# A routed two-layer expert MLP with rotation on one core: transposes as DMAs of ready-split halves, and GpSimd issuing the weight loads

## The chip, the cores and the metric

The kernel runs on one core of a Trainium2 chip. The metric is device microseconds of one execution, as a median of several runs. Engines are named as the profile does: PE is TensorE (PEld its weight loads), DVE is VectorE, ACT is ScalarE, POOL is GpSimd, SP is SyncE; PEq, ACTq, SPq and so on are their queues.

## The reference

```python
h = gelu(einsum('bsh,bhi->bsi', x, Wi[expert_idx]) + bi[expert_idx])   # exact Gelu
o = einsum('bsi,bih->bsh', h, Wo[expert_idx]) + bo[expert_idx]
r = o + x
y = (r - mean(r)) * rsqrt(var(r) + 1e-12) * gamma[expert_idx] + beta[expert_idx]
# then a rotation by two angles per batch, on each group of four columns
out = [x0*ct + x1*st, -x0*st + x1*ct, x2*cp + x3*sp, -x2*sp + x3*cp]
```

x is [128 batches, 128 tokens, 512], f32. Each batch picks one of 8 experts; Wi is [8, 512, 2048], Wo [8, 2048, 512]. The batches fall on the experts, in the order in which they are worked, as 15, 20, 15, 20, 15, 14, 14 and 15.

## The kernel before, in words

At the start the kernel sorts the batches by expert and writes small tables (`tab`): a **slot** is one batch in that order, 128 of them, and a **rank** is one expert in the order of use. Matmuls are done in f32 quality from fp16 halves: each operand is scaled by a power of two and split into a high half and a low half (value minus high), and every product takes three passes (low x high, high x low, high x high).

A slot on TensorE is a first product F (four banks of 512 hidden columns; a bank is one group of 4 x 3 matmuls of 128x512 into `z_ps`, L852) and a second product G (four groups of 12 into one bank `o_ps`, L868). Both need their left operand transposed: x as `xT16`, the hidden rows as `hT16`. Before, TensorE does that in f32, four 128x128 transposes into PSUM for a bank of hidden rows (L829) and four for x (L899). Then ScalarE copies the PSUM to fp16, which is the high half (`hi_group`, L473; `hi_x`, L459), and VectorE subtracts that from the PSUM, which is the low half (`lo_group`, L649; `lo_x`, L644).

Between the products, VectorE scales `z_ps` and adds the bias (`z_bank`, L639), ScalarE takes the Gelu (L479) and multiplies by the power of two (L481). After G, VectorE adds x (`residual`, L657, L659), normalises (`normalise`, L666 to L678) and rotates (L689 to L697); ScalarE stores the slot (L503) and loads x two slots ahead (L427).

GpSimd prepares the next rank's weights while the slots of the present one run: it sums the squares of each matrix (L393, L395, folded at L337), takes a power of two from that, and splits the quarters into fp16 halves (L343 to L345). A quarter is 1 MB, staged in one of two buffers, and each is loaded twice, so 16 loads a rank; SyncE issues them (L266) when GpSimd has raised `s_unstage`.

All is written for each engine by hand, in a fixed order with semaphores; there is no scheduler. The order on TensorE in `iteration(s)` is G(s-2) group 3, F(s) banks 0 to 2, transposes of slot s-1, F(s) bank 3, transposes of s-1 and of x(s+1), then the first three groups of G(s-1) with transposes between. One iteration of each engine's loop reads its slot's buffers and ranks from `tab` with `value_load` (a TENSOR_LOAD into a register). VectorE does, in iteration s: residual and normalise of slot s-2, low halves of s-1, the banks of s, the rotation of s-2.

## Time and profile before

| what | value |
|---|---|
| runs | 3105.28 us median of 3 (3103.02 to 3105.97) |
| profiled execution, span on the core | 3101.1 us |
| TensorE busy | 2969.8 us, 96% |
| VectorE, ScalarE, GpSimd busy | 2178.0, 1238.7, 1370.3 us (70%, 40%, 44%) |
| chain that ended last, by engine | PE 73%, DVE 17%, issue 6% |
| moved by DMA | 208.05 MB, 67 GB/s in mean |

The profiled execution's own time is not among the runs; its span is 4.2 us below their median, which is the time that lies around the span. Busy shares are averages over the whole span. GpSimd's 1370 us lie in seven stretches with idle time between them, so each engine has to be read twice: with GpSimd at work, and without.

### The profile page before, as it was taken

Reading aid. Unit: us, or ns where it says so; the run is one execution under the profiler, and the core shown is the slowest. Engines: PE = TensorE matmul, PEld = TensorE weight load, DVE = VectorE, ACT = ScalarE, POOL = GpSimd, SP = SyncE. Lnnn points to the kernel's source line nnn. Section 1 sums busy time; section 2 is a strip of 40 time slices with the busy share of each in tenths; the row PEclk is TensorE's granted clock in tenths of the full one; section 3 lists DMA queues with packets and bytes.
Section 4 is the critical chain, followed back from the end, with each engine's and each line's share of the span. In section 5 each row is a group of like instructions: output and inputs, shape, how many; then the busy total and the mean of one; then the engine's idle time right before and its main releaser. Section 6 shows DMA issues by size and latency. Waiting matters only on the chain.

```text
span 3101.1 us, 63167 instructions
## 1 busy us (share of the span) xinstructions
PE 2969.8 (96%) x14866; PEld 1506.3 (49%) x14867; DVE 2178.0 (70%) x5183; ACT 1238.7 (40%) x2073; POOL 1370.3 (44%) x1482
## 2 busy tenths in 40 slices
PE   3799999999999999999999999999999999999998
PEld 1344454455554455454455454554445454455554
DVE  4677776776677776677767767767776777676666
ACT  3433344334344334433443443443344344344342
POOL 4877307960007970477400377506871577300000
PEclk9999999999999999999999999999999999999999
DMA  5212112310012310322100312103220312100000
GB/s 194 68 61 99 42 71 78 118 61 20 27 71 75 121 62 20 115 76 90 47 27 20 112 68 101 48 24 128 102 75 27 125 61 93 50 20 24 24 20 18
DMA packets 82402, 208.05 MB, mean 67 GB/s; under 512 B 6976, under 2 KB 7104, under 8 KB 73664
## 3 DMA queue, kind: packets, MB, share of 16 engines
q1 hardware_dynamic: 45504, 140.59, 13.0%
q10 hardware_dynamic: 36864, 67.13, 6.6%
q14 instruction: 27, 0.22, 0.0%
q8 instruction: 7, 0.11, 0.0%
HBM read 174.13 MB, written 33.55 MB: 67 GB/s over the span
## 4 chain that ended last, share of the span: by engine, by line
PE 73%; DVE 17%; issue 6%; DVEq 2%; POOL 2%; ACT 0%; DMA 0%; ACTq 0%; SPq 0%; POOLq 0%
PE o_ps L868 37%; PE z_ps L852 30%; PE hT_ps L829 5%; DVE hid L639 2%; DVE y L692 2%; DVE hT L649 1%; DVE xbuf L677 1%; DVE turned L689 1%; DVE xbuf L666 1%; PE xT_ps L899 1%; DVE ln L674 1%; DVE ln L667 1%; DVE ln L676 1%; DVE xT L644 1%; DVE y L696 1%
## 5 line engine op out<-in xcount | busy, mean ns | idle before, releaser
L868 PE MATMUL o_ps<-wo,hT 128*128 x6144 | 1391.5, 379 | 55.5 <-DVE hT L649 50.6
L852 PE MATMUL z_ps<-wi,xT 128*128 x6096 | 1361.0, 380 | 8.3 <-DVE hid L639 5.5
L868 PEld LDWEIGHTS o_ps<-wo,hT 128*128 128x128 f16 x6144 | 600.7, 98 | 711.6 <-issue 83.8
L852 PEld LDWEIGHTS z_ps<-wi,xT 128*128 128x128 f16 x6096 | 597.3, 98 | 707.1 <-issue 31.6
L473 ACT ACTIVATE hT<-hT_ps 128x512 f16<-128x512 f32 x512 | 305.4, 597 | 1084.3 <-PE hT_ps L829 1084.3
L393 POOL TENSOR_TENSOR wi<-staged 128x512 f32<-128x512 f32 x112 | 124.3, 1110 | 941.8 <-DMA staged<-in_L_cond_Wi 935.2
L649 DVE TENSOR_TENSOR hT<-hT_ps,hT 128x512 f16<-128x512 f32 x512 | 350.9, 686 | 148.0 <-ACT hT L473 131.5
L639 DVE SCALAR_TENSOR_TENSOR hid<-z_ps,tok,bi_all 128x512 f32<-128x512 f32 x512 | 378.8, 740 | 0.0
L481 ACT ACTIVATE hid<-hid,tok 128x512 f32<-128x512 f32 x512 | 369.5, 722 | 16.6
L657 DVE TENSOR_SCALAR ln<-inv,ex 128x1 f32 (+1 forms) x128 | 27.4, 214 | 466.5 <-PE o_ps L868 466.5
L479 ACT ACTIVATE hid<-hid 128x512 f32<-128x512 f32 x512 | 320.7, 626 | 76.9 <-DVE hid L639 62.8
L829 PE MATMUL hT_ps<-ident,hid 128*128 128x128 f32 x2048 | 307.6, 273 | 9.4 <-ACT hid L481 9.4
L829 PEld LDWEIGHTS hT_ps<-ident,hid 128*128 128x128 f32 x2048 | 255.9, 141 | 108.5 <-ACT hid L481 9.8
L453 ACT ACTIVATE xs<-xbuf,tok 128x512 f32 (+1 forms) x128 | 92.4, 722 | 305.1 <-DVE tok L617 305.1
L446 ACT ACTIVATE xs<-xbuf 128x512 f32 (+1 forms) x128 | 80.6, 630 | 308.5 <-issue 308.4
L344 POOL TENSOR_SCALAR staged<-staged,wscale 128x512 f32<-128x512 f32 x224 | 168.2, 751 | 20.9
L345 POOL TENSOR_TENSOR wo<-staged,wo 128x512 f16<-128x512 f32 x112 | 135.5, 1210 | 9.3
L345 POOL TENSOR_TENSOR wi<-staged,wi 128x512 f16<-128x512 f32 x112 | 134.3, 1199 | 9.3
L678 DVE SCALAR_TENSOR_TENSOR xbuf<-xbuf,ln,bgb_all (+1 forms) x128 | 122.6, 958 | 18.3
L692 DVE TENSOR_TENSOR y<-xbuf,rot 128x512 f32 (+1 forms) x128 | 110.1, 860 | 28.6 <-DVE turned L689 28.4
L393 POOL TENSOR_TENSOR wo<-staged 128x512 f32<-128x512 f32 x112 | 122.3, 1092 | 17.3 <-DMA staged<-in_L_cond_Wo 10.8
L677 DVE SCALAR_TENSOR_TENSOR xbuf<-xbuf,ln,bgb_all (+1 forms) x128 | 115.3, 901 | 19.1
(131 smaller groups left out, 2162.1 us busy)
## 6 DMA issues: line engine op xcount, KB each, us to landing
staged<-in_L_cond_Wi SPq DMA_DIRECT2D x56, 1024.0 KB, 4.9
staged<-in_L_cond_Wo SPq DMA_DIRECT2D x56, 1024.0 KB, 5.3
xbuf<-in_x ACTq DMA_DIRECT2D x128, 256.0 KB, 2.6
out<-y ACTq DMA_DIRECT2D x128, 256.0 KB, 2.1
bi_all<-in_L_cond_bi SPq DMA_DIRECT2D x8, 1024.0 KB, 4.8
wi<-in_L_cond_Wi SPq DMA_DIRECT2D x4, 1024.0 KB, 8.7
wo<-in_L_cond_Wo SPq DMA_DIRECT2D x4, 1024.0 KB, 15.3
bgb_all<-in_L_cond_bo SPq DMA_DIRECT2D x8, 256.0 KB, 4.8
```

The source lines that it names most:

```text
L344: chain.step(g.tensor_scalar(raw, raw, scale, 1.0, ALU.mult, ALU.mult))
L345: chain.step(g.tensor_tensor(lo, raw, hi, ALU.subtract))
L393: chain.step(g.tensor_tensor(to, raw[:, p], raw[:, p], ALU.mult))
L473: a.activation(hT16[:, n % 2, 0].rearrange("p c t -> p (c t)"), hT_ps[:, n % 2, :], ACT.Copy).then_inc(s_hhi, 1)
L479: a.activation(hb, hb, ACT.Gelu).then_inc(s_gelu, 1)
L481: a.activation(hb, hb, ACT.Copy, scale=SH).then_inc(s_hs, 1)
L639: v.scalar_tensor_tensor(out=hid[:, hb], in0=z_ps[:, n, :], scalar=ZS, in1=row(bi_all, b, hb), op0=ALU.mult, op1=ALU.add).then_inc(s_z, 1)
L649: v.tensor_tensor(hT16[:, n % 2, 1].rearrange("p c t -> p (c t)"), hT_ps[:, n % 2, :], hT16[:, n % 2, 0].rearrange("p c t -> p (c t)"), AL ...
L692: step(v.tensor_tensor(quads(y[:]), quads(xr), table(0), ALU.mult))
L829: last = t.transpose(hT_ps[:, n % 2, c * P:(c + 1) * P], hid[:, (n * GC + c) * P:(n * GC + c + 1) * P], ident[:])
L852: last = t.matmul(z_ps[:, n, :], xT16[:, a, k, :], wi16[:, bass.ds(b, 1), w, k, cs], start=(k == 0 and (a, w) == PASSES[0]), stop=(k == KH ...
L868: last = t.matmul(o_ps[:], hT16[:, n % 2, a, c, :], wo16[:, bass.ds(b, 1), w, n * GC + c, :], start=(n == 0 and c == 0 and (a, w) == PASSE ...
```

## The change

The low and high halves are now made in rows, before the transposition. ScalarE's scaled copy writes fp16 into `h16` (or `x16`) beside Gelu's f32 rows; VectorE's subtract becomes a `scalar_tensor_tensor` with two operands in SBUF: f32 row times the power of two, minus the fp16 high half. Then SyncE's queue transposes both halves in one `dma_start_transpose` of 128x1024 fp16, 256 KB, into `hT16` (now four buffers) or `xT16` (now two). `h16` has HB = 2 buffers, so ScalarE's high copy of bank n waits for the DMA of bank n-2. TensorE's transposes, `ident` and ScalarE's copies out of PSUM go. TensorE's order becomes F(s,n), G(s-1,n) for n = 0 to 3, and `o_ps` has two banks, so the residual of a slot no longer holds up the next G; loops go over two slots, with the bank fixed in each half. GpSimd issues its own weight loads (`stage`), two quarters ahead, and its ranks are unrolled; it waits once more, half a rank in, for the layer norm of the rank before the last (`s_ln`). `xbuf` has 6 buffers for 8, and gamma, beta and bo have 2 for 3, so that VectorE has one register load less. The first expert's Wo is loaded from ScalarE's queue.

```diff
-    RB = 3
+    XB = 6
+    HB = 2
...
-        hT16 = sb("hT16", [P, 2, 2, GC, P], F16)
+        h16 = sb("h16", [P, HB, 2, BANK], F16)
+        hT16 = sb("hT16", [P, NB, 2, GC, P], F16)
         xbuf = sb("xbuf", [P, XB, H])
-        xT16 = sb("xT16", [P, 2, KH, P], F16)
+        x16 = sb("x16", [P, 2, H], F16)
+        xT16 = sb("xT16", [P, 2, 2, KH, P], F16)
         y = sb("y", [P, H])
         turned = sb("turned", [P, H])
         rot = sb("rot", [P, S, 8])
-        ident = sb("ident", [P, P])
...
-        hT_ps = pb("hT_ps", [P, 2, BANK])
-        xT_ps = pb("xT_ps", [P, BANK])
-        o_ps = pb("o_ps", [P, BANK])
+        o_ps = pb("o_ps", [P, 2, BANK])
+        sq_ps = pb("sq_ps", [P, BANK])
...
+            def transpose_x(k):
+
+                sp.wait_ge(s_xlo, 1)
+                sp.sem_clear(s_xlo)
+                sp.dma_start_transpose(xT16[:, k].rearrange("p a k t -> p (a k) t"),
+                                       x16[:].rearrange("p a n -> p (a n)")).then_inc(s_xT, 16)
+
+            def transpose_h(n):
+
+                sp.wait_ge(s_hlo[n], 1)
+                sp.sem_clear(s_hlo[n])
+                sp.dma_start_transpose(hT16[:, n].rearrange("p a c t -> p (a c) t"),
+                                       h16[:, n % HB].rearrange("p a t -> p (a t)")).then_inc(s_hT[n], 16)
+
+            def iteration(s, k, inner=False):
+                if there(s, -1, inner):
+                    transpose_h(NB - 1)
+                if there(s, 1, inner):
+                    transpose_x(1 - k)
+                if there(s, 0, inner):
+                    for n in range(NB - 1):
+                        transpose_h(n)
+
+            iteration(-1, 1)
+            iteration(0, 0)
+            pipeline(sp, iteration)
 
...
                 chain.clear()
-                boot = isinstance(r, int) and r == 1
+                boot = r == 1
+                e = slot_value(pool, EXPERT, r, E - 1)
                 before = None if boot else slot_value(pool, BEFORE, r - 1, S, 1)
 
+                def stage(j):
+                    m, q = j // (2 * Q), j % Q
+                    to = staged[:, j % 2, :]
+                    if m == 0:
+                        pool.dma_start(to, wi_quarter(e, q)).then_inc(s_stage[j % 2], 16)
+                    else:
+                        pool.dma_start(by_rows(to), wo_quarter(e, q)).then_inc(s_stage[j % 2], 16)
+
                 def quarter(j):
-                    pool.wait_ge(s_stage[j % 2], 16)
-                    pool.sem_clear(s_stage[j % 2])
+                    pool.wait_ge(s_stage[j % 2], ((r - 1) * 2 * Q + j // 2 + 1) * 16)
                     return staged[:, j % 2, :]
 
+                def used(j):
+                    if j + 2 < 4 * Q:
+                        stage(j + 2)
+
+                stage(0)
+                stage(1)
                 j = 0
                 for m, w in enumerate((wi16, wo16)):
...
-                        g.engine_nop().then_inc(s_unstage[j % 2], 1)
+                        used(j)
+                        if j == 0:
+                            load_bi(pool, e, b, s_bias[b])
+                        if j == 2 * Q:
+                            load_bgb(pool, e, b, s_bgb[b])
...
+            def hi_x(s):
+
+                act.wait_ge(s_sx, 1)
+                act.sem_clear(s_sx)
+                a.activation(x16[:, 0, :], x_of(s), ACT.Copy, scale=SX).then_inc(s_xhi, 1)
+
+            def gelu_bank(s, k, n):
+                hb = hid[:, n * BANK:(n + 1) * BANK]
+                act.wait_ge(s_z, s * NB + n + 1)
+                a.activation(hb, hb, ACT.Gelu).then_inc(s_gelu, 1)
+                act.wait_ge(s_gelu, s * NB + n + 1)
+
+
+                if n >= HB:
+                    act.wait_ge(s_hT[n - HB], (s + 1) * 16)
+                elif not isinstance(s, int) or s >= 1:
+                    act.wait_ge(s_hT[n - HB + NB], s * 16)
+                a.activation(h16[:, n % HB, 0, :], hb, ACT.Copy, scale=HSCALE[k]).then_inc(s_hhi, 1)
+
...
+            def iteration(s, k, inner=False):
+                ahead, here = there(s, 1, inner), there(s, 0, inner)
                 if there(s, 2, inner):
+                    fetch_x(s + 2, k)
+                if ahead:
+                    sum_x(s + 1, 1 - k)
                 if here:
+                    gelu_bank(s, k, 0)
+                if ahead:
+                    hi_x(s + 1)
                 if here:
+                    for n in range(1, NB):
+                        gelu_bank(s, k, n)
                 if there(s, -2, inner):
+                    store(s - 2)
...
-                def hi_group(n):
-                    G = (s - 1) * NB + n
-                    act.wait_ge(s_hT, G + 1)
-                    if inner or G >= 2:
-                        act.wait_ge(s_g2, G - 1)
-                    a.activation(hT16[:, n % 2, 0].rearrange("p c t -> p (c t)"), hT_ps[:, n % 2, :],
-                                 ACT.Copy).then_inc(s_hhi, 1)
...
             def lo_x(s):
                 dve.wait_ge(s_xhi, s + 1)
-                v.tensor_tensor(xT16[:, 1].rearrange("p k t -> p (k t)"), xT_ps[:],
-                                xT16[:, 0].rearrange("p k t -> p (k t)"), ALU.subtract).then_inc(s_xlo, 1)
-
-            def lo_group(s, n):
-                dve.wait_ge(s_hhi, (s) * NB + n + 1)
-                v.tensor_tensor(hT16[:, n % 2, 1].rearrange("p c t -> p (c t)"), hT_ps[:, n % 2, :],
-                                hT16[:, n % 2, 0].rearrange("p c t -> p (c t)"), ALU.subtract).then_inc(s_hlo, 1)
+                v.scalar_tensor_tensor(out=x16[:, 1, :], in0=row(xbuf, s % XB), scalar=SX, in1=x16[:, 0, :],
+                                       op0=ALU.mult, op1=ALU.subtract).then_inc(s_xlo, 1)
+
+            def lo_group(s, k, n):
+                hb = slice(n * BANK, (n + 1) * BANK)
+                dve.wait_ge(s_hhi, s * NB + n + 1)
+                v.scalar_tensor_tensor(out=h16[:, n % HB, 1, :], in0=hid[:, hb], scalar=HSCALE[k], in1=h16[:, n % HB, 0, :],
+                                       op0=ALU.mult, op1=ALU.subtract).then_inc(s_hlo[n], 1)
 
             os, mean, var, t, rstd = ln[:, 0:1], ln[:, 1:2], ln[:, 2:3], ln[:, 3:4], ln[:, 4:5]
...
+                    residual(s - 2, k, b2)
                 if here:
                     dve.wait_ge(s_wi, r + 1)
+                    scale_h(s, k, b)
                 if last:
+                    moments(s - 2, b2)
+                if here:
+                    z_bank(s, 0, b)
+                if ahead:
+                    scale_x(s + 1)
+                if back:
+                    lo_group(s - 1, 1 - k, NB - 1)
+                if last:
+                    root()
+                    normalise(s - 2, b2)
+                if here:
+                    z_bank(s, 1, b)
+                if ahead:
                     lo_x(s + 1)
                 if here:
+                    lo_group(s, k, 0)
+                if last:
                     rotate_products(s - 2, inner)
                 if here:
+                    z_bank(s, 2, b)
+                    lo_group(s, k, 1)
+                if last:
                     rotate_sums()
                 if here:
+                    z_bank(s, 3, b)
+                    lo_group(s, k, 2)
...
-            def transpose_h(s, n, inner):
-                G = s * NB + n
-                pe.wait_ge(s_hs, G + 1)
-                if inner or G >= 2:
-                    pe.wait_ge(s_hlo, G - 1)
-                for c in range(GC):
-                    last = t.transpose(hT_ps[:, n % 2, c * P:(c + 1) * P],
-                                       hid[:, (n * GC + c) * P:(n * GC + c + 1) * P], ident[:])
-                last.then_inc(s_hT, 1)
...
+            def second_product(s, j, n, b):
+                pe.wait_ge(s_hT[n], (s + 1) * 16)
                 for c in range(GC):
                     for a, w in PASSES:
+                        last = t.matmul(o_ps[:, j, :], hT16[:, n, a, c, :], wo16[:, bass.ds(b, 1), w, n * GC + c, :],
                                         start=(n == 0 and c == 0 and (a, w) == PASSES[0]),
                                         stop=(n == NB - 1 and c == GC - 1 and (a, w) == PASSES[-1]))
+                if n == NB - 1:
+                    last.then_inc(s_g2, 1)
+
+            def iteration(s, k, inner=False):
+                back, here = there(s, -1, inner), there(s, 0, inner)
+                boot = not inner and s == 1
+                b = b1 = r1 = None
+                if back:
+                    b1 = slot_value(pe, BUF, s - 1, 1)
+                    if not boot:
+                        r1 = slot_value(pe, RANK, s - 1, E - 1)
+                if here:
                     b, r = slot_value(pe, BUF, s, 1), slot_value(pe, RANK, s, E - 1)
+                    pe.wait_ge(s_xT, (s + 1) * 16)
+                    pe.wait_ge(s_wi, r + 1)
+                for n in range(NB):
+                    if here:
+                        first_product(s, k, n, b)
+                    if boot:
+                        wait_boot_wo(n)
+                    elif back and n == 0:
+                        pe.wait_ge(s_wo, r1 + 1)
+                        if inner or s >= 3:
+                            pe.wait_ge(s_res, s - 2)
+                    if back:
+                        second_product(s - 1, 1 - k, n, b1)
```

(Of rewritten bodies only the new side is shown.)

On VectorE, the middle of an iteration: before, from the end of the normalise (the low half of group 0 of the slot before, bank 0, rotation products, low halves of group 1 and of x, bank 1).

```order
L649 TENSOR_TENSOR hT<-hT_ps,hT 128x512 [waits s_hhi]
L635 REGISTER_ALU
L639 ISA [waits s_hT,s_g1]
L639 SCALAR_TENSOR_TENSOR hid<-z_ps,tok,bi_all 128x512
L689 ISA [waits s_ln]
L689 TENSOR_TENSOR turned<-xbuf,rot 128x512
L691 REGISTER_ALU [waits s_dve]
L692 ISA [waits s_y]
L692 TENSOR_TENSOR y<-xbuf,rot 128x512
L648 REGISTER_ALU [waits s_dve]
L649 TENSOR_TENSOR hT<-hT_ps,hT 128x512 [waits s_hhi]
L644 TENSOR_TENSOR xT<-xT_ps,xT 128x512 [waits s_xhi]
```

Now, from bank 1 (L627) on: the low half of x (L632), the low half of the *same* slot's bank 0 (L638), rotation products, bank 2.

```order
L625 REGISTER_ALU
L627 ISA [waits s_g1]
L627 SCALAR_TENSOR_TENSOR hid<-z_ps,tok,bi_all 128x512
L632 ISA [waits s_xhi]
L632 SCALAR_TENSOR_TENSOR x<-xbuf,tok,x 128x512
L638 SCALAR_TENSOR_TENSOR h<-hid,tok,h 128x512 [waits s_hhi]
L683 ISA [waits s_ln]
L683 TENSOR_TENSOR turned<-xbuf,rot 128x512
L685 REGISTER_ALU [waits s_dve]
L686 ISA [waits s_y]
L686 TENSOR_TENSOR y<-xbuf,rot 128x512
```

The low half moved from the slot before to the slot at hand (of bank 3 alone it is still the next iteration's), and its operands are `hid` and `h` in SBUF instead of `hT_ps`.

On ScalarE, the Gelu part of an iteration: before, the copies out of PSUM stand between the Gelus.

```order
L470 ISA
L472 REGISTER_ALU [waits s_hT]
L473 ACTIVATE hT<-hT_ps 128x512 [waits s_g2]
L470 REGISTER_ALU
L473 ACTIVATE hT<-hT_ps 128x512 [waits s_g2,s_hT]
L459 ACTIVATE xT<-xT_ps 128x512 [waits s_xT]
L478 ISA
L479 ACTIVATE hid<-hid 128x512 [waits s_z]
L481 ACTIVATE hid<-hid,tok 128x512 [waits s_gelu]
L470 REGISTER_ALU
L473 ACTIVATE hT<-hT_ps 128x512 [waits s_g2,s_hT]
```

Now each Gelu (L471) is followed by the high copy into `h` (L479), and the copy of banks 2 and 3 waits for the DMAs of banks 0 and 1 of the same slot.

```order
L470 REGISTER_ALU
L471 ACTIVATE hid<-hid 128x512 [waits s_z]
L479 ACTIVATE h<-hid,tok 128x512 [waits s_hT3,s_gelu]
L470 REGISTER_ALU
L471 ACTIVATE hid<-hid 128x512 [waits s_z]
L476 REGISTER_ALU [waits s_gelu]
L479 ACTIVATE h<-hid,tok 128x512 [waits s_hT0]
L470 REGISTER_ALU
L471 ACTIVATE hid<-hid 128x512 [waits s_z]
L479 ACTIVATE h<-hid,tok 128x512 [waits s_hT1,s_gelu]
```

The waits on `s_hT` (TensorE's transposes) and `s_g2` became waits on `s_hT0` to `s_hT3`, which the transposing DMAs raise.

On SyncE's queue: before, the first rank's staged loads, each behind GpSimd's release of the buffer.

```order
L266 ISA [waits s_unstage0]
L266 DMA staged<-in_L_cond_Wi 128x2048
L266 ISA [waits s_unstage1]
L266 DMA staged<-in_L_cond_Wi 128x2048
L266 DMA staged<-in_L_cond_Wi 128x2048 [waits s_unstage0]
L266 DMA staged<-in_L_cond_Wi 128x2048 [waits s_unstage1]
```

Now one loop iteration's five transposing DMAs, each behind VectorE's low half.

```order
L255 ISA [waits s_hlo3]
L256 DMA_TRANSPOSE hT<-h 128x8x128
L248 ISA [waits s_xlo]
L249 DMA_TRANSPOSE xT<-x 128x8x128
L255 ISA [waits s_hlo0]
L256 DMA_TRANSPOSE hT<-h 128x8x128
L255 ISA [waits s_hlo1]
L256 DMA_TRANSPOSE hT<-h 128x8x128
L255 ISA [waits s_hlo2]
L256 DMA_TRANSPOSE hT<-h 128x8x128
```

The queue held weight loads and holds the slots' transposes; the weight loads stand in GpSimd's own order now.

## Rows read from the trace of the kernel before

**Rows 1.** The page's totals by engine and three of its costliest groups.
```profile
PE 2969.8 (96%) x14866; PEld 1506.3 (49%) x14867; DVE 2178.0 (70%) x5183; ACT 1238.7 (40%) x2073; POOL 1370.3 (44%) x1482
...
L868 PE MATMUL o_ps<-wo,hT 128*128 x6144 | 1391.5, 379 | 55.5 <-DVE hT L649 50.6
...
L649 DVE TENSOR_TENSOR hT<-hT_ps,hT 128x512 f16<-128x512 f32 x512 | 350.9, 686 | 148.0 <-ACT hT L473 131.5
...
L481 ACT ACTIVATE hid<-hid,tok 128x512 f32<-128x512 f32 x512 | 369.5, 722 | 16.6
```

**Rows 2.** Stages: window, length, busy us (x instructions) by engine, clock, DMA share, GB/s.
```profile
460.00:692.00 232.00, 225.57 (x1124) 113.57 (x1123) 169.47 (x384) 92.76 (x157) 186.68 (x199) 1.00 0.26 89
...
2690.00:3080.00 390.00, 388.83 (x1975) 199.25 (x1973) 265.93 (x681) 157.92 (x268) 0.00 (x0) 1.00 0.06 21
```

**Rows 3.** Timeline of TensorE in one slot without GpSimd (start us, us).
```profile
2822.30 7.93 PE L852 MATMUL z_ps<-wi,xT 128*128 x36
2830.07 0.60 PE L829 MATMUL hT_ps<-ident,hid 128*128 128x128 f32 x4
2830.51 2.75 PE L852 MATMUL z_ps<-wi,xT 128*128 x12
```

**Rows 4.** Timeline of VectorE in the same slot.
```profile
2822.83 0.21 DVE L657 TENSOR_SCALAR ln<-inv,ex 128x1 f32 x1 [3.53 <-PE o_ps L868]
...
2831.55 0.75 DVE L678 SCALAR_TENSOR_TENSOR xbuf<-xbuf,ln,bgb_all  x1
2832.22 0.68 DVE L649 TENSOR_TENSOR hT<-hT_ps,hT 128x512 f16<-128x512 f32 x1
2832.82 0.74 DVE L639 SCALAR_TENSOR_TENSOR hid<-z_ps,tok,bi_all 128x512 f32<-128x512 f32 x1
2833.48 0.68 DVE L689 TENSOR_TENSOR turned<-xbuf,rot 128x512 f32 x1
...
2835.21 0.69 DVE L649 TENSOR_TENSOR hT<-hT_ps,hT 128x512 f16<-128x512 f32 x1
...
2837.07 0.42 DVE L696 TENSOR_TENSOR y<-y,turned 128x256 f32<-128x256 f32 x1
...
2840.86 0.69 DVE L649 TENSOR_TENSOR hT<-hT_ps,hT 128x512 f16<-128x512 f32 x1 [1.65 <-ACT hT L473]
...
2845.73 0.21 DVE L657 TENSOR_SCALAR ln<-inv,ex 128x1 f32 x1 [3.52 <-PE o_ps L868]
```

**Rows 5.** Timeline of all engines beside GpSimd's first rank, 116 to 121.
```profile
116.15 1.27 POOL L395 TENSOR_TENSOR wi<-wi 128x512 f32<-128x512 f32 x1
...
118.62 1.59 POOL L395 TENSOR_TENSOR wi<-wi 128x512 f32<-128x512 f32 x1
119.23 1.53 DVE L678 SCALAR_TENSOR_TENSOR xbuf<-xbuf,ln,bgb_all 128x512 f32<-128x512 f32 x1
```

**Rows 6.** Timelines of TensorE at slot 0's last group, and of all engines at the end.
```profile
107.55 2.76 PE L868 MATMUL o_ps<-wo,hT 128*128 x12 [2.85 <-POOLq L364]
...
3088.77 0.21 DVE L657 TENSOR_SCALAR ln<-inv,ex 128x1 f32<-128x1 f32 x1 [2.83 <-PE o_ps L868]
```

**Rows 7.** Timeline of ScalarE between two slots: store, branch, register load, next load.
```profile
2820.76 0.36 ACTq L503 DMA_DIRECT2D out<-y  x1
2822.68 0.35 ACTq L427 DMA_DIRECT2D xbuf<-in_x  x1
```

**Rows 8.** Timeline of GpSimd: start and end of the second rank.
```profile
460.26 4.52 POOL L393 TENSOR_TENSOR wi<-staged 128x512 f32<-128x512 f32 x4 [117.49 <-DMA staged<-in_L_cond_Wi]
...
692.10 1.15 POOL L345 TENSOR_TENSOR wo<-staged,wo 128x512 f16<-128x512 f32 x1
```

**Rows 9.** SyncE's queue: two issues of staged quarters.
```profile
451.26 1.42 SPq L266 DMA_DIRECT2D staged<-in_L_cond_Wi  x2
```

**Rows 10.** DMA issues on the page: KB each, median us from issue to landing.
```profile
staged<-in_L_cond_Wi SPq DMA_DIRECT2D x56, 1024.0 KB, 4.9
...
xbuf<-in_x ACTq DMA_DIRECT2D x128, 256.0 KB, 2.6
```

More of the change, by code:

```diff
@@ L270, in _ @@
-            rank(1, 1, 0)
-            with sp.Fori(1, E // 2) as i:
-                rank(i * 2, 0, i)
-                rank(i * 2 + 1, 1, i)
+            raw = wi16[:, 1].rearrange("p a k n -> p (a k n)").bitcast(F32)
+            for q in range(Q):
+                sp.dma_start(raw[:, q * QN:(q + 1) * QN], wi_quarter(e0, q)).then_inc(s_braw[q], 16)
+            load_bi(sp, e0, 0, s_bbias)
+            load_bgb(sp, e0, 0, s_bbias)
+            def transpose_x(k):
[3 more added lines that the diff above has]
+                                       x16[:].rearrange("p a n -> p (a n)")).then_inc(s_xT, 16)
@@ L317, in boot_bias @@
             def boot_bias():
-                pool.wait_ge(s_bias[0], 64)
+                pool.wait_ge(s_bbias, 64)
                 for n in range(NB):
@@ L389, in rank @@
                             pool.wait_ge(s_res, before)
+                        if j == 2 * Q and not boot:
+                            pool.wait_ge(s_ln, before)
                         for at in range(0, QN, PIECE):
@@ L410, in rank @@
                             split(hi[:, o], lo[:, o], raw[:, p], wscale[:, m:m + 1])
-                        g.engine_nop().then_inc(s_unstage[j % 2], 1)
+                        used(j)
                         j += 1
+                    if m == 1:
+                        pool.wait_ge(s_bgb[b], (r + 1) // 2 * 48)
                     g.engine_nop().then_inc((s_wi, s_wo)[m], 1)
-            rank(1, 1, 0)
-            with pool.Fori(1, E // 2) as i:
-                rank(i * 2, 0, i)
-                rank(i * 2 + 1, 1, i)
+            for r in range(1, E):
+                rank(r, r % 2)
         @block.scalar
@@ L583, in _ @@
             dve.wait_ge(s_rankp, 1)
-            step(v.tensor_copy(rank, xT_ps[:, 0:1]))
+            step(v.tensor_copy(rank, boot_ps[:, 0:1]))
             step(v.tensor_scalar(onehot_r, iota_f[:, 0:E], rank, None, ALU.is_equal))
@@ L718, in iteration @@
-                if last:
-                    normalise(s - 2, b3)
-                if back and here:
-                    lo_group(s - 1, 0)
-                if ahead and not inner and s == 0:
+                    scale_h(s, k, b)
+                if last:
+                    moments(s - 2, b2)
[5 more added lines that the diff above has]
+                    lo_group(s - 1, 1 - k, NB - 1)
@@ L742, in iteration @@
-                if here:
-                    z_bank(s, 3, b, inner)
-                if last and not here:
-                    rotate_products(s - 2, inner)
-                    rotate_sums()
+                    z_bank(s, 3, b)
+                    lo_group(s, k, 2)
             raws = [w[:, 1].rearrange("p a k n -> p (a k n)").bitcast(F32) for w in (wi16, wo16)]
```

342 lines of the change are left out of this document (101 added, 241 removed).

## The prediction

> **What bounds the kernel now.** I read the page's first part, then a table by stage, then one slot on each engine. TensorE is busy 96% of the span [rows 1], so the first question is when it waits at all. The table by stage answers it in two kinds of time [rows 2]. Where GpSimd is idle (2690 to 3080) TensorE is full. Where GpSimd prepares an expert (460 to 692) it is at 225.57 of 232 us, and VectorE's work is longer. The page says who ends that idle time: VectorE's low half, L649, before L868 [rows 1].
>
> In the first kind a slot is 22.90 us of TensorE and nothing else [rows 3]: 36 matmuls from 2822.30 to 2830.07, so **2.59 us for a group of 12**, and 0.435 us (2830.07 to 2830.51) for four transposes. Eight groups and five times four transposes are 20.72 + 2.18 = 22.9. VectorE in that slot goes from one L657 to the next in 22.90 us and waits 3.52 for TensorE and 1.65 for ScalarE [rows 4]; its own work is **17.7 us**.
>
> In the second kind 1124 TensorE instructions at 116 a slot are 9.69 slots, 23.9 us each. VectorE is busy 169.47/9.69 = 17.5 us a slot, against 265.93/(390/22.9) = 15.6 without GpSimd: **1.9 us more**. The timeline shows how [rows 5]: L678, 0.75 us in the free slot [rows 4], takes 1.53 there, and GpSimd's L395 beside it 1.59 where the one before took 1.27. They take turns. L649, which reads PSUM and one SBUF operand, has mean 686 ns over all 512 [rows 1] and 0.68 in the free slot: it does not suffer.
>
> **The change, part by part.** *TensorE* loses 20 transposes a slot: 2.18 us; a slot costs it at least 8 x 2.59 = 20.72. Before G(0,3) ends nothing shortens: that group starts at 107.55 (so it ends at 110.1) because GpSimd has split Wo only then [rows 6]. After it come 126 x 4 F groups and 127 x 4 G groups: 1012 x 2.59 = 2621. From the last group (3088.7) to the end of the span are 12.4 us of VectorE and store [rows 6]; they stay. **Floor: 110.1 + 2621 + 12.4 = 2744 (2743.5).** The granted clock is 1.00 in both stretches [rows 2]; I leave it there.
>
> *VectorE, free slot.* The five subtracts become instructions with a scalar and two SBUF operands, like L678: 0.67 from its start to the next one's against 0.60 for L649 [rows 4], +0.35. One more small step in the scale of x: +0.2. So 18.3. Three register loads and a branch, which now lie under the wait of 3.52 for TensorE, come into the open when VectorE no longer waits: at least 0, at most 3.5. The nearest row is ScalarE's branch and load between the issues of L503 and L427, 2821.12 to 2822.68, 1.56 us [rows 7]; I take 1.5. **19.8 us**, under 20.72.
>
> *VectorE beside GpSimd.* Now 7 instructions a slot read two SBUF operands from 128 rows (L666, L677, L678, L689, L692, L696, L697) and lose 1.9 us. The five subtracts make 12. If they don't suffer, 1.9 stays; by number 1.9 x 12/7 = 3.2. I take 3.2, since L677 and L678 are the nearest rows in form. The Trainium skill (SBUF — State Buffer, "Who interferes with whom") says that a VectorE instruction with at most one SBUF input does not contend with GpSimd, and one with two contends with a GpSimd instruction that reads SBUF. L649 against L678 agrees, and the rule speaks against moving the subtracts out of PSUM: by it the slot is 23.0, by the lower value 21.7. **Slot there: 19.8 + 3.2 = 23.0**, 2.28 over the floor.
>
> *How long that lasts.* A rank of GpSimd is 460.26 to 693.25, 233 us [rows 8]. VectorE's added 1.3 us a slot are turns that GpSimd takes, so GpSimd has to give some too: between 0 and as much, 13 us in ten slots; I take 9. Its 20 own DMA issues: two of SP's take 1.42 [rows 9], so 14 for 20. So 256, seven times: 1792 us, 77.9 slots. 77.9 x 2.28 = **178 us**.
>
> *Transposes as DMAs.* Five of 256 KB a slot on SP's queue, in the order h(s-1,3), x(s+1), h(s,0), h(s,1), h(s,2). Who waits: TensorE for h(s,n), a slot later, hence not; ScalarE, whose high-half copy of bank 2 waits for the transpose of bank 0, because h16 has two buffers. Behind that copy stand bank 3 and the store. This closes a loop: low half of (s,0), DMA (call D from its end to landing), copy 0.72 (L481 [rows 1]) and 0.25 of hand-over, low half of (s,2), and so to the low half of (s+1,0). VectorE's work from (s,2) to (s+1,0) is its 19.8 less rotation products (2833.48 to 2835.21, 1.7), two banks (0.66 each), a low half (0.67) and the sums (two of 0.42) [rows 4], 4.5: 15.3. **Slot >= 16.3 + D**; beside GpSimd 7 of the 12 contending instructions lie on it, +1.9. D is hidden up to 4.4. No transposing DMA is in the trace. The nearest are x, also 256 KB, 2.6 to landing, and a staged megabyte, 4.9 [rows 10]; with 0.35 for the issue, as of x [rows 7], and as much for the hand-over, D = 3.3 (taken, same size), up to 5.6; nothing in the rows excludes more. The loads of x and stores use 0.06 of the DMA engines, in a rank 0.26 [rows 2]; 2.5 times the former on top is 0.41: room.
>
> *At nothing:* ScalarE loses L473 and L459 and has 60% idle; weights issued from GpSimd's queue are two quarters ahead as before; GpSimd's new waits for the layer norm stand half a rank in; TensorE's four register loads run in its sequencer ahead of its matmuls.
>
> **Sum:** 2744 + 178 = 2922 of span, against 3101.1. The median of the runs, 3105.28, lies 4.2 above that span: **2926 us**.
>
> **Rivals.** (1) *VectorE never ends last.* Register loads stay hidden and contention does not grow: 18.3 + 1.9 is under 20.72 everywhere. 2744 + 4 = **2748**. For it: L649's cleanliness may be due to its fp16 operand. Against: two SBUF operands. 0.12.
>
> (2) *D is that of a megabyte*, 5.6: slot 21.9 free, 23.8 beside GpSimd. 75 x 3.1 + 51.5 x 1.2 = 294, **3042**. The two-buffer ring is then the bound. 0.12.
>
> (3) *The other side: the ring of two h16 buffers with a slow transpose.* The same loop; with 75 slots at 18.2 + D and 51.5 at 16.3 + D it makes up the 357 us of gain at **D = 6.1**. At D = 7: 75 x 4.5 + 51.5 x 2.6 = 470, **3218**. For it: no row excludes it, a megabyte already takes 5. Against: 256 KB of x land in 2.6 [rows 10]. The Trainium skill (VectorE: DVE Perf Modes, "The three transpose paths") gives 1309 ns for a 128x128 block by DMA and 390 ns on TensorE; worked out as eight blocks one after another, an estimate, that is 10.5 us a transpose and 52 a slot, some 6800 us in all. No run here shows it. 0.13.
>
> (4) *GpSimd pays for its issues.* A rank of 242 + 20c must end within an expert: 14 x 23 = 322 for the two of 14 slots whose successors are prepared late. At c = 6: 362, 40 late twice, and 17 late at each of three of 15 slots (345): some 131 more, **3057**. Against: SP's 0.7 [rows 9]. 0.06.
>
> **How the numbers follow.** Forecast 0.57, rivals 0.12, 0.12, 0.13, 0.06. The forecast's own range is 2830 (contention 1.9, slot 21.7: 82 x 0.98 = 80) to 2995 (slot 24: 75 x 3.3 = 247). The range 2750 to 3080 takes in rivals 1 and 4 at their edge, 2, and half of the register bound. Within 0.2% (6 us, what a measurement of this kernel can tell) lies only D near 6.1: 0.02. Slower: the rest of rival 3, 0.13. Faster 0.85.
>
> **What would show it.** Right: free stretches at 20.7 to 20.8 us a slot with TensorE full; ranks near 256 us with 23 us a slot, VectorE above 85% busy there, and the new low halves at about 0.75 free and 1.1 or more beside GpSimd. The SP queue's rows show D. Wrong: low halves that wait for ScalarE's copy and copies that wait for the DMA in free stretches too (2, 3); TensorE idle at expert boundaries, released by GpSimd (4); a rank with TensorE full (1).

## The result, and the profile after

The changed kernel takes 3023.38 us (median of 4, 3022.0 to 3027.84) against 3104.82 before: ratio 0.9743, interval 0.9729 to 0.9757. It is faster by 81 us, where 179 were forecast; the forecast 2926 lies 97 us too low. A run's time is 1.7 us longer than its span (3023.2 for 3021.5), and not 4.2 as was taken from a run and a profile that are not the same execution. The kernel before was measured again beside each set of experiments and took 3101.2 to 3102.4 us there, some 3 less than here, so differences of a few us between the experiments and the change are not read.

The page of the kernel after, its totals and four of its groups, which answer to [rows 1]:

```profile
PE 2744.7 (91%) x12306; PEld 1220.8 (40%) x12307; DVE 2377.5 (79%) x5177; ACT 887.4 (29%) x1433; POOL 1603.3 (53%) x1619
...
L825 PE MATMUL z_ps<-wi,xT 128*128 x6096 | 1449.0, 389 | 173.3 <-DMA xT<-x 119.5
...
L638 DVE SCALAR_TENSOR_TENSOR h<-hid,tok,h 128x512 f16<-128x512 f32 x512 | 494.4, 966 | 43.5 <-ACT h L479 31.0
...
L479 ACT ACTIVATE h<-hid,tok 128x512 f16<-128x512 f32 x512 | 369.6, 722 | 281.1 <-DMA hT<-h 262.0
```

TensorE's work fell by 225 us of busy time, but its share fell too, from 96% to 91%: it waits. The low half L638, which took the place of L649 (686 ns), takes 966 in mean: 1048 in the stretch 460 to 690, beside GpSimd, and 748 in 2690 to 2990, where GpSimd is idle.

```profile
L638 DVE SCALAR_TENSOR_TENSOR h<-hid,tok,h 128x512 f16<-128x512 f32 x39 | 40.9, 1048 | 4.0 <-ACT h L479 3.0
...
L638 DVE SCALAR_TENSOR_TENSOR h<-hid,tok,h 128x512 f16<-128x512 f32 x57 | 42.6, 748 | 3.9 <-ACT h L479 2.3
```

The table by stage, columns as in [rows 2], shows where TensorE waits:

```profile
460.00:690.00 230.00, 207.26 (x925) 91.70 (x924) 187.58 (x387) 65.46 (x108) 184.48 (x188) 0.96 0.55 139
896.00:1165.00 269.00, 245.31 (x1094) 108.66 (x1093) 221.86 (x450) 74.44 (x123) 220.01 (x218) 0.97 0.54 139
2690.00:2990.00 300.00, 296.69 (x1371) 133.78 (x1370) 229.38 (x580) 94.15 (x154) 0.00 (x0) 1.00 0.39 85
```

A slot is now 96 matmuls. In the last stretch, without GpSimd, 1371/96 = 14.28 slots in 300 us are **21.0 us** each (22.9 before; 20.72 forecast), and TensorE is full. In the stretch 460 to 690, beside GpSimd, 925/96 = 9.64 slots in 230 us are 23.9 us each, in 896 to 1165 they are 23.6 (23.0 forecast). VectorE is busy 19.5 us a slot in the first of these and 16.1 without GpSimd: 3.4 more (1.9 before, 3.2 forecast).

Single stretches mislead by some tenths, so here is the same count over the whole span: the seven ranks (115 to 382.5, 441.5 to 709.3, 896.1 to 1165.3, 1246.7 to 1514.7, 1702.9 to 1969.3, 2050.7 to 2320.1 and 2381 to 2649.9), the six breaks between them, and the last stretch, to 2995.

| | slots | us a slot | over 20.72 a slot, us |
|---|---|---|---|
| ranks | 79.8 | 23.5 (before 24.1, 67.4 slots) | 225 (forecast 178) |
| breaks | 29.9 | 22.0 (before 22.8) | 39 (forecast 0) |
| last stretch | 16.3 | 21.2 (before 22.8) | 6 (forecast 0) |

Together these are 270 of the 277 us that the span lies above the forecast's floor of 2744. A slot gained 0.5 us beside GpSimd and 0.8 to 1.6 elsewhere, but 12 more slots than before lie beside GpSimd. The breaks lose most just behind a rank. There GpSimd issues the next rank's first two megabytes at once, and TensorE then waits for a transpose, 2.8 to 5.7 us in five of the six breaks. Behind the second rank:

```profile
711.21 1.14 POOL L372 DMA_DIRECT2D staged<-in_L_cond_Wi  x2 [1.89 <-issue]
...
722.14 4.81 PE L841 MATMUL o_ps<-wo,hT 128*128 x12 [5.15 <-DMA hT<-h]
```

```profile
709.00:735.00 26.00, 20.85 (x88) 8.92 (x87) 18.35 (x50) 8.60 (x14) 1.45 (x3) 0.87 0.62 151
```

VectorE's timeline in a slow slot beside GpSimd, 29.0 us from 583.9 to 612.9, shows what it can lose (start, length, idle before):

```profile
595.93 1.53 DVE L672 SCALAR_TENSOR_TENSOR xbuf<-xbuf,ln,bgb_all  x1
...
598.83 1.75 DVE L638 SCALAR_TENSOR_TENSOR h<-hid,tok,h 128x512 f16<-128x512 f32 x1
...
604.48 1.26 DVE L690 TENSOR_TENSOR y<-y,turned 128x256 f32<-128x256 f32 x1
...
609.15 0.77 DVE L638 SCALAR_TENSOR_TENSOR h<-hid,tok,h 128x512 f16<-128x512 f32 x1 [1.35 <-ACT h L479]
...
612.86 0.21 DVE L646 TENSOR_SCALAR ln<-inv,ex 128x1 f32 x1 [2.93 <-issue]
```

Several instructions with two SBUF operands take about twice what they take without GpSimd (0.75; 0.42 for L690), others do not: the four low halves of this slot take 0.85, 1.75, 0.77 and 0.77. The last low half waits for ScalarE. The 2.93 us before L646 are released by nothing that the profile shows; the register loads and the branch stand there. ScalarE's and TensorE's rows in the same slot show that both wait for a transpose, after GpSimd has issued a load:

```profile
600.45 0.80 POOL L374 DMA_DIRECT2D staged<-in_L_cond_Wo  x1 [0.42 <-POOL wo L407]
...
608.40 0.72 ACT L479 ACTIVATE h<-hid,tok 128x512 f16<-128x512 f32 x1 [3.86 <-DMA hT<-h]
608.51 2.76 PE L841 MATMUL o_ps<-wo,hT 128*128 x12 [2.37 <-DMA hT<-h]
```

The transposes themselves are nearly as short as was forecast, most of the time. The answer on their line gives issue (ns, min/median/max) and landing:

```profile
L256 SPq DMA_TRANSPOSE hT<-h x512: 1231/1232/5082, 69.0 to 3002.2; - x171
...
DMA to landing us min/median/max: 3.0/3.1/10.7
```

So the median is 3.1 us to landing (2.6 for a plain 256 KB in [rows 10]), but the longest is 10.7, and an issue, 1.23 us, can take 5.1. What the ring waits for is longer than that, even without GpSimd, since the issue of x's transpose stands in front of that of bank 0 on the queue:

```profile
2720.57 0.75 DVE L638 SCALAR_TENSOR_TENSOR h<-hid,tok,h 128x512 f16<-128x512 f32 x1
2720.76 1.23 SPq L249 DMA_TRANSPOSE xT<-x  x1
2722.20 15.66 SPq L256 DMA_TRANSPOSE hT<-h  x4
...
2725.36 0.72 ACT L479 ACTIVATE h<-hid,tok 128x512 f16<-128x512 f32 x1 [0.86 <-DMA hT<-h]
```

The low half of bank 0 ends at 2721.32 and the copy of bank 2 starts at 2725.36: 4.0 us. The estimate of 10.5 us for eight blocks one after another, from the Trainium skill (VectorE: DVE Perf Modes, "The three transpose paths"), is not what happens to a transpose of 128x1024 here.

A rank of GpSimd, second of seven, and its own issues:

```profile
441.49 4.71 POOL L405 TENSOR_TENSOR wi<-staged 128x512 f32<-128x512 f32 x4 [55.92 <-DVE xbuf L648]
...
708.16 1.16 POOL L339 TENSOR_TENSOR wo<-staged,wo 128x512 f16<-128x512 f32 x1
```

```profile
L372 POOL DMA_DIRECT2D staged<-in_L_cond_Wi x56: 528/593/859, 107.7 to 2489.8; - x56
```

267.8 us, against 233 [rows 8] and 256 forecast; an issue costs GpSimd 0.6 us for a quarter of Wi, and 0.8 for one of Wo (L374).

### The profile page after: what moved, and what is told of

It reads as the page before. It is cut to its first block, busy times and chain, and to the rows that moved or that the text cites. A ratio compares the mean times of both kernels' runs of the same rounds, so it can differ in the third digit from the quotient of the medians.

```text
span 3021.5 us, 54615 instructions
## 1 busy us (share of the span) xinstructions
PE 2744.7 (91%) x12306; PEld 1220.8 (40%) x12307; DVE 2377.5 (79%) x5177; ACT 887.4 (29%) x1433; POOL 1603.3 (53%) x1619
## 3 DMA queue, kind: packets, MB, share of 16 engines
q1 hardware_dynamic: 677568, 173.95, 29.9%
## 4 chain that ended last, share of the span: by engine, by line
PE 29%; DVE 29%; DMA 23%; issue 11%; DVEq 6%; ACTq 1%; POOL 1%; ACT 1%; SPq 0%; POOLq 0%
DMA xbuf<-in_x 16%; PE z_ps L825 15%; PE o_ps L841 14%; DVE h L638 7%; DMA hT<-h 5%; DVEq L195 3%; DVE xbuf L671 2%; DVE hid L627 2%; DVE x L632 2%; DVE ln L665 2%; DVE ln L667 2%; DVE xbuf L654 1%; DVE y L686 1%; DVE turned L683 1%; DMA xT<-x 1%
## 5 line engine op out<-in xcount | busy, mean ns | idle before, releaser
L825 PE MATMUL z_ps<-wi,xT 128*128 x6096 | 1449.0, 389 | 173.3 <-DMA xT<-x 119.5
L841 PE MATMUL o_ps<-wo,hT 128*128 x6144 | 1423.8, 382 | 47.7 <-DMA hT<-h 35.0
L825 PEld LDWEIGHTS z_ps<-wi,xT 128*128 128x128 f16 x6096 | 607.8, 100 | 945.7 <-issue 287.9
L471 ACT ACTIVATE hid<-hid 128x512 f32<-128x512 f32 x512 | 322.0, 629 | 1507.4 <-DVE hid L627 1506.2
L638 DVE SCALAR_TENSOR_TENSOR h<-hid,tok,h 128x512 f16<-128x512 f32 x512 | 494.4, 966 | 43.5 <-ACT h L479 31.0
L479 ACT ACTIVATE h<-hid,tok 128x512 f16<-128x512 f32 x512 | 369.6, 722 | 281.1 <-DMA hT<-h 262.0
L627 DVE SCALAR_TENSOR_TENSOR hid<-z_ps,tok,bi_all 128x512 f32<-128x512 f32 x512 | 382.2, 747 | 80.1 <-DVE y L686 28.1
L338 POOL TENSOR_SCALAR staged<-staged,wscale 128x512 f32<-128x512 f32 x224 | 197.7, 883 | 20.9
L646 DVE TENSOR_SCALAR ln<-inv,ex 128x1 f32 (+1 forms) x128 | 27.3, 214 | 211.5 <-issue 173.8
L460 ACT ACTIVATE sq_ps<-xbuf 128x512 f32 (+1 forms) x128 | 77.0, 601 | 286.5 <-DMA xbuf<-in_x 286.5
L405 POOL TENSOR_TENSOR wo<-staged 128x512 f32<-128x512 f32 x112 | 130.4, 1165 | 7.4
L407 POOL TENSOR_TENSOR wi<-wi 128x512 f32<-128x512 f32 x84 | 123.0, 1465 | 6.6
L337 POOL TENSOR_SCALAR wo<-staged,wscale 128x512 f16<-128x512 f32 x112 | 118.0, 1053 | 10.3
L654 DVE TENSOR_TENSOR xbuf<-xbuf,bgb_all (+1 forms) x128 | 108.4, 847 | 18.7
L407 POOL TENSOR_TENSOR wo<-wo 128x512 f32<-128x512 f32 x84 | 119.5, 1423 | 6.6
```

Of the source, the lines that this page charges most:

```text
L338: chain.step(g.tensor_scalar(raw, raw, scale, 1.0, ALU.mult, ALU.mult))
L405: chain.step(g.tensor_tensor(to, raw[:, p], raw[:, p], ALU.mult))
L407: chain.step(g.tensor_tensor(acc[:, p], acc[:, p], sq[:, p], ALU.add))
L471: a.activation(hb, hb, ACT.Gelu).then_inc(s_gelu, 1)
L479: a.activation(h16[:, n % HB, 0, :], hb, ACT.Copy, scale=HSCALE[k]).then_inc(s_hhi, 1)
L627: v.scalar_tensor_tensor(out=hid[:, hb], in0=z_ps[:, n, :], scalar=ZS, in1=row(bi_all, b, hb), op0=ALU.mult, op1=ALU.add).then_inc(s_z, 1)
```

## The experiments

Two theories stood against each other. **T**: beside GpSimd VectorE's work ends last, because twelve of its instructions take turns with GpSimd's. **R and Q**: the transposes are late, because h16 has two buffers (R), or because weight loads share the DMA engines with them (Q).

### e1_hb4: four buffers of h16

```diff
-    XB = 6
-    HB = 2
+    XB = 5
+    HB = 4
```

> Edit: h16 has four buffers instead of two (x has five buffers instead of six, which holds nothing up), so ScalarE's high copy no longer waits for a DMA of the same slot. Theory T (beside GpSimd VectorE's own work is the bound, since twelve of its instructions take turns with GpSimd): 3000 to 3025 us, as the 262 us that ScalarE waits are off the path. Rival R (the ring of two buffers with the DMA's round trip is the bound): most of the 265 us that the rank slots lie above 20.72 go, 2780 to 2880.

2977.0 us (2973.8 to 2983.1), 46 below the change. ScalarE's wait for the DMAs of h (262 us) is gone from its list of waits. Neither theory had this: the ring is not the bound, but it is on the path for a part. By the same count as above a slot in the ranks falls from 23.5 to 22.9 us, and the ranks lie 175 us over the floor instead of 225; the breaks stay (45 us for 39). VectorE's waits for ScalarE, for the high copy and for the sum of squares of x, fall from 54 us to 4. So with the ring out of the way the ranks cost what the forecast had for them, 178.

### e2_pool_idle: loads without arithmetic

```diff
-                        for at in range(0, QN, PIECE):
+                        for at in range(0, QN if r <= 2 else 0, PIECE):
...
+                    if r <= 2:
+                        fold(acc)
```

> Edit: for the last five of seven ranks GpSimd leaves out its arithmetic (squares, fold, scales, split), so that the later experts run with the weights of earlier ones; it still issues every load and waits for it. T: 5/7 of 265 us go, about 2835 (2810 to 2870). Rival Q (the issues from GpSimd's queue and the weight loads beside the transposes on the DMA engines cost it): at most 40 us go, 2980 or more.

3020.6 us (3014.7 to 3032.6): no change at all. By number that is in Q's range and far from T's, but it decides nothing, since both expectations had the spacing of the loads wrong. With no arithmetic between them the 16 MB of a rank come in bursts, and in the 59 us from 895 to 954 TensorE does 119 matmuls, little more than a slot. The DMA issues there (KB each, median us to landing):

```profile
staged<-in_L_cond_Wi POOLq DMA_DIRECT2D x6, 1024.0 KB, 17.4
...
hT<-h SPq DMA_TRANSPOSE x5, 22.0
xT<-x SPq DMA_TRANSPOSE x1, 25.2
```

A transpose beside a burst of loads takes 22 us instead of 3.1. That is a price of the loads, but not that of the change, where they are spread; e6 was made for that.

### e3_gelu_psum: one SBUF operand in four subtracts

```diff
-                a.activation(hb, hb, ACT.Gelu).then_inc(s_gelu, 1)
+                a.activation(z_ps[:, n, :], hb, ACT.Gelu).then_inc(s_gelu, 1)
...
-                a.activation(h16[:, n % HB, 0, :], hb, ACT.Copy, scale=HSCALE[k]).then_inc(s_hhi, 1)
+                a.activation(h16[:, n % HB, 0, :], z_ps[:, n, :], ACT.Copy, scale=HSCALE[k]).then_inc(s_hhi, 1)
...
-                v.scalar_tensor_tensor(out=h16[:, n % HB, 1, :], in0=hid[:, hb], scalar=HSCALE[k], in1=h16[:, n % HB, 0, :],
+                v.scalar_tensor_tensor(out=h16[:, n % HB, 1, :], in0=z_ps[:, n, :], scalar=HSCALE[k], in1=h16[:, n % HB, 0, :],
...
-                pe.wait_ge(s_z, (s - 1) * NB + n + 1)
+                pe.wait_ge(s_hT[n], s * 16)
```

> Edit: ScalarE writes Gelu into z_ps (PSUM), and the high copy and the low half read it there, so that four of the five subtracts have one SBUF operand again; F waits for the transposes of the slot before. T: 8 contending instructions for 12, 3.7 us a slot become 2.5, and a subtract is 0.07 shorter: 1.5 us on 83 slots, about 2895 (2860 to 2930). R: 3005 to 3030. Q: 3005 to 3030.

2922.8 us (2915.7 to 2931.1), 101 below the change and inside T's range. The low half's row:

```profile
L637 DVE SCALAR_TENSOR_TENSOR h<-z_ps,tok,h 128x512 f16<-128x512 f32 x512 | 380.9, 744 | 48.6 <-ACT h L479 34.9
```

The same instruction on the same data takes 744 ns instead of 966 in mean, and 742 in the middle of a rank (863 to 1116), so beside GpSimd it loses nothing any more. The edit changes a little more than where that operand lies: ScalarE's two instructions are some 30 ns shorter (601 for 629, 687 for 722), and the first product waits for the transposes. The ring is as before (ScalarE still waits 222 us for it). Here the rule weighed in the prediction (the Trainium skill, SBUF — State Buffer, "Who interferes with whom") agrees with the trace.

### e4_two_loads: a register load less on VectorE

The edit also moves the scale step behind the moments, and lets it wait for the first product in place of the weights' semaphore.

```diff
-                    b, r = slot_value(dve, BUF, s, 1), slot_value(dve, RANK, s, E - 1)
+                    b = slot_value(dve, BUF, s, 1)
...
-                    dve.wait_ge(s_wi, r + 1)
-                    scale_h(s, k, b)
...
+                        dve.wait_ge(s_g1, s * NB + 1)
+                    scale_h(s, k, b)
```

> Edit: VectorE loads two registers a slot instead of three (the rank of the slot is not read; the bias-and-scale step waits for the first product's bank 0, behind which the weights' semaphore lies). T with the loads in the open on VectorE's path: 0.6 us on 83 slots, about 2973 (2955 to 2990); free slots stay at 20.7 to 21.1. If the loads are hidden: 3015 to 3030. R: 3015 to 3030.

3014.6 us (3006.2 to 3015.0), 9 below the change, where 50 were expected; some 3 of the 9 go with the difference between the sets of runs. In the free stretch, by the same row as for the change,

```profile
2690.00:2990.00 300.00, 298.54 (x1380) 134.81 (x1379) 230.67 (x569) 96.95 (x157) 0.00 (x0) 1.00 0.41 86
```

1380/96 = 14.38 slots are 20.87 us each, 0.13 less; 48 such slots are 6 us. In the ranks a slot stays at 23.5, so beside GpSimd the third load was not what ended last.

### e5, e6 and e12: GpSimd's reads and its loads apart

In the last five ranks e5 has the arithmetic without the loads (of weights, bias and layer-norm rows); e6 the loads, with fills that read nothing in place of the arithmetic; e12 fills and no loads. The fills were to take as long as the arithmetic and did not: a rank lasts 268 us in the change, 248 in e5, 207 in e6 and 187 in e12.

```diff
+                    if r > 2:
+                        return
                     m, q = j // (2 * Q), j % Q
```

```diff
+                            if r > 2:
+                                for _ in range(W * (2 if q else 1)):
+                                    chain.step(g.memset(to, 0.25))
+                                continue
                             chain.step(g.tensor_tensor(to, raw[:, p], raw[:, p], ALU.mult))
```

The first piece is e5's (with the waits on those loads), the second the first of e6's four fills; e12 has both.

> Edit: for the last five of seven ranks GpSimd issues no weight loads and waits for none, but does all its arithmetic on what lies in the staged buffers (so the later experts have the weights of an earlier quarter). Theory T (turns with GpSimd's arithmetic): the 3.7 us a slot stay; 2960 to 3020 us. Theory Q (the weight loads hold the transposes up on the DMA engines): 5/7 of 265 us go, 2820 to 2860. Both halves (T and Q): turns leave about 22.9 a slot, 2950 to 2980.

> Edit: for the last five ranks the loads stay and GpSimd's arithmetic is replaced by constant fills of about the same length, which read nothing, so that the loads keep their distances (these experts run with constant weights). T: 2820 to 2870. Q: 2990 to 3025. Both: about 2870 to 2950, and it shows what the loads alone cost when they are spread.

> Edit: for the last five of seven ranks both are gone, GpSimd's reads (constant fills in place of the arithmetic) and the weight loads; these experts run with constant weights. It is the base of the two runs that take one of them away. If turns and loads are all that lies above the free slot: 123 slots at 21.0 with two full ranks of 38 us above, 2835 to 2860 us. Then turns alone cost some 160 and loads alone some 75 of the five ranks' part, and together less than their sum. If something else of GpSimd's ranks costs time (its waits, its semaphores): 2880 or more.

3008.9 us (3004.6 to 3010.9) for e5, in T's range; 2925.5 (2913.8 to 2930.8) for e6, in the range for both; 2862.6 (2859.7 to 2864.9) for e12, a little above its range. The same stretch, 950 to 1150, in the change, e5, e6 and e12 (columns as in [rows 2]):

```profile
950.00:1150.00 200.00, 180.55 (x797) 79.49 (x795) 164.36 (x347) 56.46 (x94) 159.14 (x162) 0.96 0.53 133
```

```profile
950.00:1150.00 200.00, 182.11 (x814) 80.72 (x813) 167.37 (x349) 57.49 (x95) 160.97 (x161) 0.97 0.36 77
```

```profile
950.00:1150.00 200.00, 190.98 (x871) 85.52 (x870) 147.80 (x375) 61.39 (x101) 132.42 (x249) 0.99 0.63 151
```

```profile
950.00:1150.00 200.00, 196.47 (x905) 88.14 (x903) 148.91 (x374) 63.50 (x105) 117.60 (x225) 1.00 0.41 89
```

With 96 matmuls a slot these are 24.1, 23.6, 22.0 and 21.2 us a slot, and VectorE is busy 19.8, 19.7, 16.3 and 15.8 of them. In e6 and e12 the end of the stretch lies behind the rank (it ends at 1102.8 and 1080.6); over the whole of the five ranks a slot takes 23.6, 23.8, 22.4 and 21.2 us. So for five ranks, over e12: reads alone 146 us, loads alone 63, both 161 (the change). T carries most of it. The 63 us are a price at a faster rate of loads than in the change, and without GpSimd's reads.

Beside the reads the loads cost 15 us, and not in the ranks: there a slot is no shorter without them. VectorE's waits for ScalarE do fall in these ranks, from 18 us to under 1, but it is busy 20.0 us a slot for 19.5, while GpSimd does the same arithmetic in a rank that is 20 us shorter. The 15 us are in the breaks. Without loads TensorE's waits behind a rank are gone, and the five breaks lie 18 us above the floor instead of 34. The stretch behind the second rank in e5:

```profile
711.00:737.00 26.00, 24.63 (x115) 11.09 (x114) 20.03 (x58) 8.71 (x14) 0.76 (x1) 1.00 0.38 81
```

The prices of reads and loads overlap by 48 us. That a slot which VectorE already stretches hides a late transpose would explain it; no run shows it by itself.

### e8_piece256: GpSimd in pieces of half the length

```diff
-            PIECE = 512
+            PIECE = 256
```

> Edit: GpSimd works in pieces of 256 columns instead of 512, twice the instructions of half the length. T: VectorE waits for one piece at a time, so a lost turn costs about half, 3.7 becomes 2 to 2.5 us a slot, on some 10% more slots: 2920 to 2975. Q: 3010 to 3050, as the loads stay.

3026.1 us (3023.7 to 3030.2): nothing gained. T's range is missed, and by number it is in Q's. The low half falls to 869 ns in mean (966), and a slot in the ranks to 23.3 us (23.5), 0.3 less where T had 1.2 to 1.7; and GpSimd pays for the short pieces, and TensorE waits for weights at the ends of ranks (groups of the page, then TensorE's waits: total, times, longest):

```profile
L405 POOL TENSOR_TENSOR wo<-staged 128x256 f32<-128x256 f32 x224 | 168.5, 752 | 16.2
```

```profile
PE o_ps L841 <- POOLq L431: 29.5, 3, 20.3
```

Two pieces are 1.50 us where one of 512 took 1.17 (130.4 us for 112): a rank lasts some 330 us for 268, and 100 slots for 80 lie beside GpSimd. Loads and reads are both still there, so this run does not tell T from Q.

### e7, e9, e10 and e11: a version that is faster than both

e7 has e1 and e3 together. e9 adds to it that residual, layer norm and rotation keep their rows in PSUM:

```diff
-                v.scalar_tensor_tensor(out=xr, in0=o_ps[:, k, :], scalar=os, in1=xr, op0=ALU.mult, op1=ALU.add).then_inc(s_res, 1)
+                v.scalar_tensor_tensor(out=o_ps[:, k, :], in0=o_ps[:, k, :], scalar=os, in1=xr, op0=ALU.mult, op1=ALU.add).then_inc(s_res, 1)
...
-                xr = row(xbuf, s % XB)
+                xr = o_ps[:, k, :]
...
-                step(v.tensor_tensor(quads(turned[:]), quads(xr), table(4), ALU.mult))
+                step(v.tensor_tensor(quads(boot_ps[:]), quads(xr), table(4), ALU.mult))
...
-                            pe.wait_ge(s_res, s - 2)
+                            pe.wait_ge(s_done, s - 2)
```

e10 is e9 with the edit of e4, and e11 is e10 with HB = 2 and XB = 6 again.

> Edit: Gelu through PSUM (one SBUF operand in four subtracts) and four buffers of h16 together. If the two gains (100 and 46 us) are of different waits: 2865 to 2885. If they are the same wait: 2915 to 2925.

> Edit: on top of Gelu through PSUM and four buffers, the residual, the layer norm and the rotation keep their rows in PSUM (o_ps, and the freed bank of the start for the second product of the rotation), so that of the twelve instructions with two SBUF operands only the low half of x is left. Theory T: the turns fall from 2.3 us a slot to about 0.3, rank slots come down to 21.0 to 21.6 from 22.3; 2800 to 2840 us. If the weight loads beside the transposes are the bound that is left (Q): 2865 to 2895.

> Edit: the kernel before this one with two register loads on VectorE for three. If VectorE's own work still ends last: 0.3 us a slot in free stretches as in the run with two loads alone, and up to 0.6 beside GpSimd, 2765 to 2815. If TensorE or the transposes end last: within 10 us of the kernel before this one.

> Edit: the kernel before this one with two buffers of h16 again. With the turns gone, VectorE's part of the loop through the ring is shorter, so the round trip has more room; if the weight loads lengthen it, two buffers cost 15 to 45 us here too; if the ring only mattered because VectorE was late, under 10 us.

2891.6 us (2885.1 to 2894.0) for e7, 7 above its range: the two gains add for the most part, 132 of 147. The breaks are now at 21.0 us a slot, with the same loads at their start. 2810.5 (2803.3 to 2828.3) for e9, as T had it. **2794.5** (2789.8 to 2797.1) for e10, ratio 0.9005 to the kernel before (0.8989 to 0.9021). 2854.3 (2840.7 to 2856.5) for e11: the two buffers cost 60 us here, more than in the change and more than expected (15 to 45). e10 by stage, in the second rank (410 to 646) and without GpSimd:

```profile
412.00:649.00 237.00, 232.93 (x1074) 104.97 (x1073) 182.87 (x450) 72.40 (x123) 186.27 (x219) 1.00 0.63 155
2500.00:2700.00 200.00, 199.22 (x922) 89.93 (x921) 153.72 (x390) 61.02 (x104) 0.00 (x0) 1.00 0.41 87
```

1074/96 = 11.19 slots of 21.2 us beside GpSimd, 20.8 without: nearly the 20.72 of rival 1, reached by taking the second SBUF operand away, with two more buffers and one register load less. In e11 ScalarE waits for the transposes again (its waits: total, times, longest):

```profile
ACT h L479 <- DMA hT<-h: 340.8, 255, 8.4
```

With the turns gone, the round trip through the ring is what is left: a slot in the ranks takes 21.9 us for the 21.2 of e10.

## Why the prediction was right or wrong

- **Direction, and half of the mechanism,** were right. The slots of the last stretch are bound by TensorE, and those beside GpSimd mostly by VectorE: of 23.6 us a slot in the last five ranks it is busy for 19.5, loads registers for 1.2, has some 2.5 of short gaps between its own instructions, and waits 0.3 for ScalarE. The range held the time. The size was wrong: 81 us of 179.
- **"D is hidden up to 4.4"** and **"0.41: room"** are the step that failed. The sum took the ring and the transposes as off the path, with D = 3.3. From the end of a low half to the copy that waits for its transpose it is 4.0 in the free slot shown, since an issue takes 1.23 us where 0.35 was put, and x's issue stands in front. That leaves 0.4 of the 4.4. Beside a weight load a transpose takes up to 10.7 us to land and its issue up to 5.1. A mean share of the DMA engines says nothing of what a transpose meets when a megabyte has just been issued. I had put the slow transpose into rivals 2 and 3 as one value for all time; it is neither. What it cost is in the next two points.
- **"Slot there: 19.8 + 3.2 = 23.0"** measures 23.5, and the ranks make 225 us of the 178. The turns in it were well sized (3.4 by the same rows). With four buffers (e1) the slot is 22.9 and the ranks make 175 us, so the ring is what the sum lacked here. "256" became 267.8, since turns and waits lengthen GpSimd too, so that 79.8 slots lie in the ranks for 77.9.
- **Floor.** TensorE's 2.18 us went, but the slots outside the ranks are not at 20.72, as the sum had them: 39 us in the breaks and 6 in the last stretch. e5 gives 16 us of the breaks to the loads that GpSimd issues behind a rank; in e7 the same loads cost next to nothing, as the breaks are at 21.0. In the stretch 2690 to 2990 a slot lies 0.28 above; by e4 the third register load makes 0.13 of that, at most. The rest stays open, as does TensorE's own wait under "issue" before L825 (33.3 us in 44 times): the forecast put its register loads at nothing, and no run shows whether these are they.
- **What adds up:** 47 us from the ranks and 45 from outside them are 92 of the 97. The forecast had added 4.2 us for the time around the span, which is 1.7. The rest, some 7, lies at the start, at the end and in the gaps between the windows.
- **Register loads.** 1.5 was taken for three. VectorE's list of waits gives it 1.75 (99 times, 173.8 us). In e4 that entry is 79.5 us, yet the time falls by 9 at most, so most of what it frees is taken up by other waits.
- **Rivals.** 1 did not happen, and e10 shows what it takes. 2 and 3 did not happen as a steady D, since the last stretch is at 21.0 us a slot. 4 is out: an issue from GpSimd's queue costs it 0.6 to 0.8 us, not 6, and TensorE waits for GpSimd's weights 0.3 us in all after the start.

VectorE's waits in the changed kernel, for its register loads and for ScalarE, on which these points rest:

```profile
DVE ln L646 <- issue: 173.8, 99, 3.1
...
DVE h L638 <- ACT h L479: 31.0, 25, 4.3
...
DVE tok L605 <- ACT sq_ps L460: 23.0, 19, 3.9
```

## What to carry to other kernels

Before moving work of VectorE from PSUM to SBUF, count how many of its instructions read two SBUF operands while GpSimd reads SBUF: here the low half lost 0.3 us in mean (1048 ns for 748) and up to 1.0 in the rows shown, and keeping one operand in PSUM, where ScalarE can just as well write it, was worth 101 us for four of them (e3), more than the whole change. A DMA that stands in a loop of the kernel is to be priced beside the largest other transfer that may be in flight, and given more buffers than its median asks for. An edit whose gain is a sum over stages is to be read by stage, over all of each stage and not over one window: the breaks between GpSimd's ranks were neither like the ranks nor like the last stretch.
